# Four graph layers in float32: scores of 32-row heads on four row tiles, transposed inputs laid out before the launch, and a new order on every engine

### What is the reference?

```python
# layer 0: 8 heads of 32, log(adj) as bias, projection, residual, layer norm
logits = einsum('bhqd,bhkd->bhqk', q, k) / sqrt(32) + log(clip(adj, 1e-8))[:, None]
x = layer_norm(x + einsum('bhqk,bhkd->bhqd', softmax(logits), v) @ Wo.T + bo)
# layer 1: one head of 256, masked where adj == 0, projection, residual, layer norm
scores = where(adj == 0, -1e18, (x @ Wq + bq) @ (x @ Wk + bk).T / 16)
attn = where(adj == 0, 0, softmax(scores))
x = layer_norm(x + (attn @ x) @ Wc)
# layer 2: 8 heads of 32, bias a_i + c_j + b_g + log(adj + 1e-9), residual
# layer 3: f = x @ fc.T + b; leaky_relu(q_i + k_j + (1 - adj) * -1e9), softmax, @ f, + x
```

### Which lines change?

- Queries and keys of layers 0 and 2 become plain float32 tiles, not `hi`/`lo` pairs. Each head's scores are one float32 matmul of 32 contraction rows by 128 columns; the four heads of a group sit on the four row tiles of TensorE and write four different PSUM banks. `KD` and the DMAs that spread the keys are gone. Both graphs and all eight heads of a layer are scored in one step over all four banks.
- `x` also comes in transposed from the host (`in_xt`), as do the weights and the biases, so the transposes of layer 0's input and those of the weights are gone.
- Layer 2's attention output stays transposed: `XT3` is the sum of that output and `X2T`, and only then is it transposed once, for the last residual.
- Layer 1's `gamma` and `beta` are applied on ScalarE as it evicts the transposed tile; its softmax is normalised when the residual is added, and its mask tile is gone.
- Moved between engines: the two layer-norm scalings, `XT[0].lo`, `XT[2].lo`, `XT[1].hi` and the addition of `U1` to `BIAS1` go from VectorE to GpSimd; `QT[0]`, `G1` and `A1T` go from ScalarE to VectorE.
- The order of steps on every engine, the pipeline's stages (now up to 6 turns behind) and the users of each bank are made anew. `adj` is loaded four times for each pair, straight into the tile that uses it.

```diff
+ALL_MASKED = 1.0e29
...
+def head_of(m, r):
+    return R * (r // 2) + 2 * m + r % 2
...
-        KT = Joined("KT", C, G * P)
...
-        KD = Joined("KD", G * C, R * P)
...
+        score_ps = ctx.enter_context(nc.psum_tensor("score_ps", [P, R, C, G, P], F32))
...
+        QT = {l: sb(f"QT{l}", C, G * P) for l in (0, 2)}
+        KT = {l: sb(f"KT{l}", C, G * P) for l in (0, 2)}
...
+            0: [(2, t2_sb[0]), (0, t0_sb[0]), (2, et2_sb[0]), (0, et0_sb[0])],
+            1: [(2, t2_sb[1]), (0, t0_sb[1]), (2, et2_sb[0]), (0, et0_sb[0])],
+            2: [(1, et0_sb[1]), (2, t2_sb[2]), (0, t0_sb[2]), (2, et2_sb[1])],
+            3: [(1, et0_sb[1]), (2, t2_sb[3]), (0, t0_sb[3]), (2, et2_sb[1])],
+            4: [(1, y0_sb), (4, out_sb), (1, y1_sb)],
+            5: [(3, xt3_sb), (0, v0_sb), (4, e3t_sb), (3, f3a_sb),
+            (3, u3_sb), (-1, k0_sb)],
+            6: [(1, ot0_lo), (2, v2a_sb), (2, k2_sb), (2, bias2_sb),
+            (1, g1_sb), (1, t1_sb), (1, a1t_sb), (1, ct1_lo)],
+            7: [(2, x2t_sb), (2, q2_sb), (2, v2b_sb), (1, x1t_sb),
+            (3, f3b_sb), (-1, q0_sb), (3, x3_sb)],
...
-            def spread(l):
-                for r in range(R):
-                    q = slice(r * HD, (r + 1) * HD)
-                    sp.dma_start(KD.both[q, :, :, r * P:(r + 1) * P].bitcast(F32).rearrange("p s n k -> p (s n) k"),
-                                 KT.both[q].bitcast(F32).rearrange("p s c (g k) -> p (s c g) k", g=G)
-                                 ).then_inc(keys_spread[l], 16)
...
+                    xt_src = xt_dram[v] if t.fixed else xt_dram[bass.ds(v, 1)].rearrange("u p n -> p (u n)")
+                    sp.dma_start(X0T[:].rearrange("p c k -> p (c k)"), xt_src).then_inc(x0t_in, 16)
...
-            def transpose_x(l, x_, bank):
-                for g in range(G):
-                    for c in range(C):
-                        mm = nc.tensor.transpose(work[:, bank, c * G * P + g * P:c * G * P + (g + 1) * P],
-                                                 x_[:, g, c * P:(c + 1) * P], ident[:])
-                mm.then_inc(xt_ps[l], 1)
...
-            def scores(l, g):
+            def scores(l):
                 for m in range(C):
-                    mm = product(score_ps[:, g * C + m, :],
-                                 [(cut(QT[l], slice(None), m, slice(g * P, (g + 1) * P)), cut(KD, slice(None), m * G + g))])
-                mm.then_inc(s_ps[l][g], 1)
-            def turn_probs(l, g):
-                for h in range(H):
-                    mm = nc.tensor.transpose(score_ps[:, 2 * g + h // R, (h % R) * P:(h % R + 1) * P],
-                                             E[l][:, g, h, :], ident[:])
-                mm.then_inc(et_ps[l][g], 1)
-            def values(l, g, bank):
-                for m in range(C):
-                    for r in range(R):
-                        h = m * R + r
-                        mm = nc.tensor.matmul(work[r * HD:(r + 1) * HD, bank, m * G * P + g * P:m * G * P + (g + 1) * P],
-                                              V[l][:, g, h * HD:(h + 1) * HD], ET[l][:, g, h, :], start=True, stop=True)
-                mm.then_inc(ot_ps[l][g], 1)
+                    for g in range(G):
+                        for r in range(R):
+                            q = slice(r * HD, (r + 1) * HD)
+                            mm = nc.tensor.matmul(score_ps[:, r, m, g, :], QT[l][q, m, g * P:(g + 1) * P],
+                                                  KT[l][q, m, g * P:(g + 1) * P], start=True, stop=True)
+                return mm
+            def turn_probs(l, u):
+                for r in (2 * u, 2 * u + 1):
+                    for m in range(C):
+                        for g in range(G):
+                            mm = nc.tensor.transpose(score_ps[:, r, m, g, :], E[l][:, r, m, g, :], ident[:])
+                return mm
+            def values(l, u, bank):
+                for g in range(G):
+                    for j in range(R):
+                        m, r = j // 2, 2 * u + j % 2
+                        h = R * u + j
+                        mm = nc.tensor.matmul(work[j * HD:(j + 1) * HD, bank, u * G * P + g * P:u * G * P + (g + 1) * P],
+                                              V[l][:, g, h * HD:(h + 1) * HD], ET[l][:, r, m, g, :], start=True, stop=True)
+                return mm
...
+                    turn_probs(0, 1).then_inc(et0_ps[1], 1)
...
+                    t.wait_ge(k2_sb, t.now(2))
+                    t.wait_ge(et0_sb[0], t.was(0))
+                    t.wait_ge(et0_sb[1], t.now(1))
+                    scores(2).then_inc(s2_ps, 1)
...
+                    t.wait_ge(q0_sb, t.now(0))
+                    t.wait_ge(k0_sb, t.now(0))
+                    t.wait_ge(t2_sb[0], t.now(2))
+                    t.wait_ge(t2_sb[1], t.now(2))
+                    t.wait_ge(t2_sb[2], t.now(2))
+                    t.wait_ge(t2_sb[3], t.now(2))
+                    scores(0).then_inc(s0_ps, 1)
...
+                    t.wait_ge(xt2_ps, t.now(2))
+                    t.wait_ge(xt2_lo, t.was(2))
+                    t.wait_ge(xt3_sb, t.was(2))
+                    for c in range(C):
+                        ins = nc.scalar.activation(X2T[:, c, :], work[:, 3, c * G * P:(c + 1) * G * P], ACT.Identity,
+                                                   bias=beta1[:, c:c + 1], scale=gamma1[:, c:c + 1])
+                    ins.then_inc(x2t_sb, 1)
+                    t.wait_ge(x2t_sb, t.now(2))
+                    t.wait_ge(v2b_ps, t.was(2))
+                    nc.scalar.activation(XT[2].hi[:], X2T[:], ACT.Copy).then_inc(xt2_hi, 1)
...
+                    nc.scalar.activation(X3[:], by_graph(3), ACT.Copy).then_inc(x3_sb, 1)
...
-            def biased_lo(s, bank, b_):
...
+                    t.wait_ge(exp1_sb, t.now(1))
+                    nc.vector.reciprocal(INV1[:], SUM1[:]).then_inc(inv1_sb, 1)
+                    t.wait_ge(inv1_sb, t.now(1))
+                    nc.vector.scalar_tensor_tensor(out=RS1[:], in0=NM1[:], scalar=ALL_MASKED, in1=INV1[:], op0=ALU.is_lt,
+                                                   op1=ALU.mult).then_inc(rs1_sb, 1)
...
+                    for m in range(C):
+                        ins = nc.vector.tensor_scalar(QT[0][:, m, :], work[:, 3, m * G * P:(m + 1) * G * P], bq0[:, m:m + 1],
+                                                      SC, ALU.add, ALU.mult)
+                    ins.then_inc(q0_sb, 1)
...
+                    t.wait_ge(xt2_ps, t.was(1))
+                    for g in range(G):
+                        ins = nc.vector.scalar_tensor_tensor(out=Y[1][:, g, :], in0=work[:, 0, g * D:(g + 1) * D],
+                                                             scalar=RS1[:, g:g + 1], in1=X1[:, g, :], op0=ALU.mult, op1=ALU.add)
+                    ins.then_inc(y1_sb, 1)
...
-                        ins = nc.vector.scalar_tensor_tensor(
-                            out=A1[:, g * P:(g + 1) * P], in0=E1[:, g * P:(g + 1) * P], scalar=RS1[:, g:g + 1],
-                            in1=MASK1[:, g * P:(g + 1) * P], op0=ALU.mult, op1=ALU.mult)
-                    ins.then_inc(a1_sb, 1)
...
+                    t.wait_ge(ot2_ps[1], t.now(2))
+                    t.wait_ge(x2t_sb, t.now(2))
+                    t.wait_ge(xt3_hi, t.was(2))
+                    t.wait_ge(x3_ps, t.was(2))
+                    nc.vector.tensor_tensor(XT3[:], by_chunk(1), X2T[:], ALU.add).then_inc(xt3_sb, 1)
...
-                    t.wait_ge(rstd_sb[0], t.now(0))
-                    for g in range(G):
-                        ins = nc.vector.tensor_scalar(Y[0][:, g, :], Y[0][:, g, :], MV[0][:, g, 0:1], RSTD[0][:, g:g + 1],
-                                                      ALU.subtract, ALU.mult)
-                    ins.then_inc(z_sb[0], 1)
...
+                    t.wait_ge(s1_ps, t.was(0))
+                    for m in range(C):
+                        ins = nc.vector.tensor_scalar(G1[:, m, :], work[:, 2, m * G * P:(m + 1) * G * P], c1[:, m:m + 1],
+                                                      None, ALU.add)
+                    ins.then_inc(g1_sb, 1)
...
+                    t.wait_ge(a1t_ps, t.now(0))
+                    t.wait_ge(ct1_ps, t.was(0))
+                    nc.vector.tensor_copy(A1T[:], work[:, 2, 0:G * P]).then_inc(a1t_sb, 1)
...
+                    t.apart()
+                    t.wait_ge(rstd1_sb, t.now(2))
+                    for g in range(G):
+                        ins = nc.gpsimd.tensor_scalar(Y[1][:, g, :], Y[1][:, g, :], MV[1][:, g, 0:1], RSTD[1][:, g:g + 1],
+                                                      ALU.subtract, ALU.mult)
+                    ins.then_inc(z1_sb, 1)
+                    t.wait_ge(xt2_hi, t.now(2))
+                    t.wait_ge(v2b_ps, t.was(2))
+                    nc.gpsimd.tensor_tensor(XT[2].lo[:], X2T[:], XT[2].hi[:].bitcast(F32), ALU.subtract).then_inc(xt2_lo, 1)
+                    t.apart()
+                    t.wait_ge(mv0_sb, t.now(1))
```

(213 more changed lines are left out.)

1349 lines of the change are left out of this document (553 added, 796 removed), and 8 rows, old and new, of the table _INS.

### Where does the old version spend its time?

How to read it: one execution, slowest core, us unless ns; L and a number is a source line. 1 busy time by engine, 2 the same in 40 slices (tenths; PEclk the granted TensorE clock), 3 DMA queues, 4 the chain that set the end, 5 groups by cost and what they waited for, 6 DMA issues and landing times. The chain is left out here.

```text
span 2340.9 us, 61318 instructions
## 1 busy us (share of the span) xinstructions
PE 2143.2 (92%) x18497; PEld 1884.7 (81%) x18497; DVE 2091.3 (89%) x8532; ACT 1707.3 (73%) x6165; POOL 1109.5 (47%) x914
## 2 busy tenths in 40 slices
PE   4699999999999999999999999999999999999986
PEld 3588888888888888888888888888888888888874
DVE  2599999999999999999999999999999999999973
ACT  2477777778778778777777877877877777777762
POOL 1344544544544554454454454454445445445431
PEclk8899999999999999999999999999999999999987
DMA  3122122122212212212212221221221221222210
GB/s 90 25 46 56 38 58 49 44 52 49 54 42 49 58 38 50 57 38 58 50 41 56 49 49 48 49 58 38 49 58 38 54 54 38 58 49 46 51 28 23
DMA packets 195041, 113.50 MB, mean 48 GB/s; under 512 B 11686, under 2 KB 194748, under 8 KB 195004
## 3 DMA queue, kind: packets, MB, share of 16 engines
q1 hardware_dynamic: 193120, 110.67, 20.1%
q0 software_dynamic: 480, 1.05, 0.3%
q10 hardware_dynamic: 1404, 1.32, 0.2%
HBM read 29.11 MB, written 16.78 MB: 20 GB/s over the span
## 5 line engine op out<-in xcount | busy, mean ns | idle before, releaser
L1243 POOL TENSOR_TENSOR E<-E,RS 128x1024 f32<-128x1024 f32 x256 | 488.1, 1907 | 773.3 <-DVE RS L944 767.4
L752 ACT ACTIVATE E<-E,NM 128x128 f32<-128x128 f32 x2048 | 791.1, 392 | 10.0 <-DVE NM L935 10.0
L935 DVE CUSTOM_DVE_ANT_0 E<-score_ps,BIAS 128x128 f32<-128x128 f32 x2048 | 451.1, 284 | 33.4 <-PE score_ps L378 33.2
L752 ACT ACTIVATION_READ_ACCUMULATOR E<-E,NM 128x1 f32 x2048 | 392.6, 192 | 0.0
L378 PE MATMUL score_ps<-KD,QT_hi 128*128 128x512 f32 x1024 | 346.2, 419 | 14.8 <-issue 7.1
L461 PE MATMUL score_ps<-ident,E 128*128 128x128 f32 x2048 | 275.8, 279 | 17.2 <-POOL E L1243 17.1
L469 PE MATMUL work<-ET,V 128*32 128x128 f32 x4096 | 166.4, 280 | 99.0 <-DVE KT L949 81.3
L461 PEld LDWEIGHTS score_ps<-ident,E 128*128 128x128 f32 x2048 | 229.1, 143 | 32.4 <-POOL E L1243 19.4
L469 PEld LDWEIGHTS work<-ET,V 128*32 128x32 f32 x4096 | 98.8, 109 | 170.3 <-issue 126.2
L378 PEld LDWEIGHTS score_ps<-KD,QT_hi 128*128 128x128 f32 x1024 | 174.6, 190 | 56.3 <-issue 25.5
L841 ACT ACTIVATE XT_hi<-work 128x512 fp32r<-128x512 f32 x64 | 38.2, 597 | 227.1 <-PE work L436 227.1
(11 more groups left out here) (199 smaller groups left out, 6949.3 us busy)
## 6 DMA issues: line engine op xcount, KB each, us to landing
KD<-KT SPq DMA_DIRECT2D x512, 128.0 KB, 2.8
X<-in_x SPq DMA_DIRECT2D x64, 256.0 KB, 2.8
out<-OUT SPq DMA_DIRECT2D x64, 256.0 KB, 2.6
adjs<-in_adj SPq DMA_DIRECT2D x64, 128.0 KB, 2.6
ET<-in_Wk ACTq DMA_DIRECT2D x2, 256.0 KB, 11.2
ET<-in_Wq SPq DMA_DIRECT2D x2, 256.0 KB, 13.6
ET<-in_Wv SPq DMA_DIRECT2D x2, 256.0 KB, 14.7
ET<-in_Wo ACTq DMA_DIRECT2D x1, 256.0 KB, 5.1
```

What stands on the lines that cost most here:

```text
L752: ins = nc.scalar.activation(E[l][:, g, h, :], E[l][:, g, h, :], ACT.Exp, scale=-1.0, bias=NM[l][:, j:j + 1], accum_out=SUM[l][:, j:j + 1])
L935: ins = nc.vector.tensor_tensor_reduce(out=E[l][:, g, h, :], in0=score_ps[:, g * C + m, r * P:(r + 1) * P], in1=bias[:, g * P:(g + 1) * P] ...
L1243: nc.gpsimd.tensor_tensor(E[l][:, g], E[l][:, g], RS[l][:, g * H:(g + 1) * H].unsqueeze(2).to_broadcast([P, H, P]), ALU.mult).then_inc(pro ...
```

### How fast was the old version?

| what | value |
| --- | --- |
| median of 3 runs | 2342.62 us (2340.49 to 2343.13) |
| span of the profiled execution | 2340.9 us |
| TensorE (PE) matmul, busy | 2143.2 us (92%), 18497 instructions |
| TensorE weight loads (PEld), busy | 1884.7 us (81%) |
| VectorE (DVE), busy | 2091.3 us (89%), 8532 instructions |
| ScalarE (ACT), busy | 1707.3 us (73%) |
| GpSimd (POOL), busy | 1109.5 us (47%) |
| mean granted TensorE clock | 0.983 |

### What happened to the run time?

Slower: a run takes 12.0% more time than it did.

The changed kernel takes 2628.28 us (2601.22 to 2630.11, 4 runs) against 2341.55 us (2337.78 to 2343.13, 4 runs) for the kernel before. The ratio is 1.1204, with a 95% interval of 1.1155 to 1.1254: it is 12% slower. The prediction was 1960 us.

The account below looks back on a forecast made before the run. The prediction took TensorE and VectorE together as the bound, their floor falling from 33 to about 27 us; 29 us a turn gave 64 x 29 = 1856, plus about 110 of filling and draining: 1966, stated as 1960 us, between 1860 and 2090.

Parts of the forecast that it names:

- a turn of 29 us: Steady loop of the changed kernel: expected time per turn, above a floor of about 27 us because not all is reached.
- greatest sum of work: Busiest engine's work per turn: TensorE 27 us, against VectorE 24, ScalarE near 25.5 and GpSimd about 22.
- The ring through the four score banks: Scores, 16 VectorE shifts, other layer's scores, 16 shifts, transposes and evictions form one cycle of some 24 us plus hand-overs.
- The slow way round: Score-bank cycle and GpSimd's new work serialise the turn to 37 us, about 2480 us in all; chance of slower 0.05.
- The scores' cost before: TensorE's old fp32r scores, 56.4 + 33.0 = 89.4 us, taken as 8.5 us a turn that goes away.
- The filling and draining: Time outside the 64 steady turns, at start and end of the run: about 110 us, as in the kernel before.

### Why was the prediction wrong?

**The main cause.** The rewritten kernel is slower because its new order ties all engines and the DMA queue into one ring of waits that takes 40.2 us to go round, where a turn of the loop took 34.6 us before. TensorE, which has less to do, is busy for only 78% of the steady stretch, against 94% before. Two segments of that ring are shown by experiment. The store of the output stands fifth in the DMA queue's list, behind a reload that must wait for layer 1's shifted scores, and VectorE then waits 3.4 us a turn for that store: with the store put first and nothing else touched, the kernel took 2357.3 us instead of 2628.3. The two layer-norm scalings were moved to GpSimd, where one takes 1.23 to 1.26 us: with them back on VectorE, at 0.41 us, and nothing else touched, it took 2340.7 us. With both it took 2157.0 us, 0.9225 of the kernel before. So these two placements cost 471 us, and everything else in the change, taken together, gains 7.8%. How much of that gain comes from the cheaper scores, from the transposed inputs or from the rest of the new order was not tried.

**The step that failed: a turn of 29 us, from a greatest sum of work of 27 us plus 2 us.** I added up each engine's work and took the greatest sum; for all that a result waits on its way through the new lists I allowed those 2 us, without following any path but the score banks'. The sums were right for VectorE, 24 us (24.4 measured in one 41 us stretch of the changed kernel), and ScalarE, 25.5 (25.7); they were short for GpSimd, 22 (24.8), and for TensorE, 27 (29.2 with both repairs, at full clock). None of them comes near the 40.2 us that the turn took. That path was not the one that closes at 40.2 us. The step would have failed without the two placements too: with both repaired the turn is 32.4 us, and 2157.0 us still lies above the 2090 us at which my range ended. The kernel before had given the wrong lesson here: its TensorE was busy for 94% of the time, so its order happened to hide nearly every latency, and I let the new order inherit that. The new code had it in plain sight: the list of the DMA queue showed the store behind a wait for `t1_sb`, and VectorE's list showed `OUT` waiting for the store just ahead of `CT_hi`, on which TensorE's next projection waits. Following one value round those lists would have found it.

**The ring through the four score banks (scores, shifts on VectorE, the other layer's scores, shifts, transposes): not what limits here.** I had put it at 24 us plus hand-overs. It exists in the code, but the turn came down to 35.5 us with the store first, to 35.6 with the scalings on VectorE and to 32.4 with both, without a change in any score step, so at 40.2 us it was not the limit. Whether it limits at 32.4 us was not tried.

**The slow way round was named with the wrong mechanism in part.** I gave 5% to a turn of 37 us from the score banks' ring and GpSimd's new work. GpSimd's part was real, as latency and not as load: it was busy for only 61% of the stretch, and with the store alone moved its 24 us of work a turn stayed while the time fell by 271 us. The latency of its steps was priced at nothing, since I asked only whether its total stays below the others'. The Trainium skill, page "GPSIMD Engine Reference", section 4.1 "Engine selection", advises VectorE for elementwise work and gives GpSimd as about twice as slow with two inputs and roughly at line rate with one. Here a scaling with one tensor input and two per-partition scalars was three times as slow, 1.23 against 0.41 us. For this form the measurement contradicts the page's line rate, and the measurement decides.

**Terms of the sum that were mis-sized.** The scores' cost before was taken as 8.5 us a turn, the busy times of two groups added up. Matmuls overlap, and each group counts its own tail: in the timeline the four blocks of scores last 1.6 us each, 6.5 us a turn. The new ones last 1.17 us a layer, 2.35 us a turn, where I took 3 to 5. These two errors nearly cancel: the scores give back 4.2 us a turn, and I had taken 4.5. Yet with both repairs in place TensorE's busy time is 29.2 us a turn (360.61 of 400 us, turn 32.4) against 32.7 before, 3.5 us less where I took 6. So some 2 us lie elsewhere; which matmuls hold them was not settled. The filling and draining went the other way: 2628 - 64 x 40.2 leaves 55 us, where I took 110 and the kernel before has 126 by its turn of 34.6 us. Layer 0's first residual is written at 49.1 us instead of 69.6, which fits that weights and inputs come in transposed; and 73 us follow its last one instead of 97. Neither part was isolated.

**A cost that was missing: the clock.** The profile of before has 1.00 in the steady stretch, and I kept it. The windows view of the changed kernel shows TensorE's clock in one turn (columns: us, busy of PE, PEld, DVE, ACT, POOL, clock, DMA share, GB/s):

```profile
1224.00:1226.00 2.00, 0.18 (x2) 0.00 (x0) 1.04 (x3) 2.00 (x4) 0.00 (x0) 1.00 0.58 181
1226.00:1228.00 2.00, 0.79 (x3) 0.79 (x4) 1.93 (x7) 0.33 (x1) 0.38 (x1) 0.74 0.00 0
1228.00:1230.00 2.00, 2.00 (x12) 2.00 (x11) 0.32 (x1) 0.00 (x0) 1.52 (x1) 0.50 0.00 0
1230.00:1232.00 2.00, 2.00 (x18) 2.00 (x17) 1.63 (x5) 0.77 (x1) 0.00 (x0) 0.91 0.00 0
...
1238.00:1240.00 2.00, 2.00 (x11) 2.00 (x11) 0.00 (x0) 1.97 (x8) 1.12 (x1) 0.50 0.00 0
```

TensorE idled for 3.0 us until 1227.2 and for 2.0 us until 1236.4. Each time the clock then stood at 0.50, which is 1.2 GHz instead of 2.4, and the matmuls that follow are just the ones on the ring: layer 1's projection, and layer 0's value and output projections. The Trainium skill, page "TensorE: Matmul & The Clock Gate", section "What's actually happening", puts it so: "the default state is throttled, and activity releases the throttle." This trace agrees, and so does the kernel in which TensorE repeated 8 transposes and 8 value products three more times in those gaps: granted clock 0.99 instead of 0.92, 2527.1 us instead of 2628.3. The price shows without added work as well: with the store put first, a turn at full clock took 34.8 us and the next one, with half-clock stretches, 36.5 us.

### What carries over to other kernels?

When every engine's order is made anew, the greatest sum of work is only a lower bound; before believing it, follow one value round the lists (what each step waits for, what stands before it in its own list) and add up the latencies until it comes back to the same step. Look first at a list that mixes loads and stores, since a store that is long ready can stand behind a load that waits for something late, and whoever needs the buffer pays for it. Moving a step to a slower but idler engine is free only where nobody waits for its result, and an idle TensorE costs twice, because the work after the gap may run at half clock.

### What was not expected of the hardware?

- A scaling of 128 x 256 float32 on VectorE took 1.21 us on average in the kernel before and 0.41 us in the one with the scalings put back, the same instruction on the same shape. The average hides two lengths, as the span of the 22 durations before shows (ns, shortest/median/longest):

```profile
L1057 DVE TENSOR_SCALAR Y<-Y,MV,RSTD x22: 399/1194/2145, 1000.7 to 1347.3; 128x256 f32<-128x256 f32 x22
```

In the timeline the first of a pair starts at 1035.53 and takes 1.98 us, beside a GpSimd product that runs from 1035.46 to 1037.36. The second takes 0.40 us with no GpSimd instruction beside it. All six pairs between 1000 and 1200 us look like that. In the changed kernel two equal product-and-sum steps, one behind the other, took 0.42 and 1.50 us; the first began at 1211.09, the second at 1211.43 and ended at 1212.9, beside a subtraction of 1.47 us that GpSimd ran from 1211.18 to 1212.65. The Trainium skill, page "GPSIMD Engine Reference", section 8 "Key points", says that GpSimd shares its memory interfaces with VectorE and contends with some of its instructions. The durations fit that, but no run here separated it from other causes.
- Doing more work on TensorE made the kernel 101 us faster.
- Four row tiles of 32 rows ran 16 head scores of 128 x 128 in float32 in 1.17 us, though each of the 32 matmul records has a mean of 283 ns; one layer's scores as fp32r halves had taken 3.25 us.
